# A vision transformer layer: new order of the first two groups, and their values placed in two halves

**Profiler page.** How to read it: one execution, slowest core, us unless ns; L and a number is a source line. 1 busy time by engine, 2 the same in 40 slices (tenths; PEclk the granted TensorE clock), 3 DMA queues, 4 the chain that set the end, 5 groups by cost and what they waited for, 6 DMA issues and landing times.

```text
span 216.3 us, 6104 instructions
## 1 busy us (share of the span) xinstructions
PE 204.5 (95%) x2483; PEld 185.8 (86%) x2483; DVE 134.5 (62%) x390; ACT 104.3 (48%) x252; POOL 30.2 (14%) x36
## 2 busy tenths in 40 slices
PE   7999899996879999999999999999999898999995
PEld 3777899985768999899989998999898888889994
DVE  1001776984499788948794889488945747555201
ACT  0202052561328951894289428942892585354240
POOL 9100248020013001300130013001301000111000
PEclk9999999998599999999999999999999999999999
DMA  6998771632421361341230122011300121010011
GB/s 172 355 365 259 253 239 58 180 40 54 60 117 39 33 188 45 35 149 36 48 31 0 39 49 29 5 36 45 31 3 36 39 28 11 3 41 0 2 39 55
DMA packets 35964, 17.55 MB, mean 81 GB/s; under 512 B 28256, under 2 KB 33248, under 8 KB 35936
## 3 DMA queue, kind: packets, MB, share of 16 engines
q1 hardware_dynamic: 34464, 14.77, 26.7%
q10 hardware_dynamic: 1472, 2.38, 3.5%
HBM read 13.88 MB, written 3.27 MB: 79 GB/s over the span
## 4 chain that ended last, share of the span: by engine, by line
PE 83%; DVE 8%; ACT 3%; issue 3%; DMA 1%; POOL 0%; SPq 0%; DVEq 0%; ACTq 0%
PE d L295 34%; PE mid L295 27%; PE a_ps L295 8%; PE v L295 4%; PE a_ps L419 3%; PE a_ps L396 3%; PE v L346 2%; DMA pinv_s<-pinvt 1%; PE v L347 1%; DVE st L893 1%; DVE wt_s L935 1%; ACT qZ L700 1%; ACT pT L684 1%; DVE ssum L925 1%; DVE ssub L919 1%
## 5 line engine op out<-in xcount | busy, mean ns | idle before, releaser
L1163 POOL TENSOR_TENSOR rstd<-ve,mhalf 128x2 f32<-128x2 f32 (+1 forms) x18 | 12.4, 690 | 167.5 <-DVE ve L897 167.5
L295 PE MATMUL d<-xT,win_s 128*128 128x256 f32 x210 | 27.1, 283 | 0.8 <-DVE wt_s L1022 0.4
L295 PEld LDWEIGHTS d<-xT,win_s 128*128 128x128 f32 x210 | 25.3, 188 | 2.1 <-DVE xT L911 0.6
L677 ACT ACTIVATE pexp<-ssub 128x272 f32<-128x272 f32 x16 | 6.9, 429 | 33.9 <-DVE ssub L919 33.8
L916 DVE TENSOR_REDUCE smax<-mid 128x24 f32<-128x408 f32 x16 | 9.2, 578 | 13.6 <-PE mid L295 13.6
L761 ACT ACTIVATE gl<-d,bin_s 128x256 f32<-128x256 f32 x42 | 16.5, 478 | 2.4 <-PE d L295 2.3
L295 PE MATMUL mid<-w_s,gl 128*128 128x192 f32 x96 | 17.4, 328 | 0.0
L295 PE MATMUL d<-w_s,gl 128*128 128x192 f32 x96 | 17.0, 327 | 0.0
L684 ACT ACTIVATE pT<-a_ps 102x512 f32<-102x512 f32 x15 | 9.0, 597 | 14.9 <-PE a_ps L396 14.9
L295 PEld LDWEIGHTS d<-w_s,gl 128*128 128x128 f32 x96 | 15.7, 190 | 0.1
L295 PEld LDWEIGHTS mid<-w_s,gl 128*128 128x128 f32 x96 | 15.5, 190 | 0.1
(11 more groups left out here) (138 smaller groups left out, 441.8 us busy)
## 6 DMA issues: line engine op xcount, KB each, us to landing
x_s<-xt SPq DMA_DIRECT2D x6, 768.0 KB, 6.2
wt_s<-wt SPq DMA_DIRECT2D x8, 288.0 KB, 4.4
x_s<-xt ACTq DMA_DIRECT2D x2, 768.0 KB, 5.9
v_dram<-wt_s SPq DMA_DIRECT2D x8, 192.0 KB, 2.0
vbd<-v_dram SPq DMA_DIRECT2D x96, 16.0 KB, 2.0
out_p<-wt_s SPq DMA_DIRECT2D x8, 192.0 KB, 1.9
pinv_s<-pinvt SPq DMA_DIRECT2D x8, 128.0 KB, 5.5
w_s<-w ACTq DMA_DIRECT2D x1, 576.0 KB, 3.9
```

Of the source, the lines that this page charges most:

```text
L295: return pe.matmul(out, lhsT, rhs, start=start, stop=stop)
L677: act.activation(pexp[:].rearrange("p t (c k) -> p c t k", c=HSETS)[:, 0:2], ssub[:, 1:5, :].rearrange("p (c t) k -> p c t k", c=2), ACT.E ...
L1163: pool.tensor_tensor(rstd[:, ln, at:at + n], ve[:, ln, at:at + n], mhalf[:, 0:n], ALU.pow).then_inc(pool_rstd, 1)
```

**Timings so far.**

- median of 3 runs: 216.15 us (216.11 to 218.48)
- profiled execution: 218.17 us, span 216.3 us, mean granted clock 0.984
- TensorE, matmuls: 204.5 us busy, 95% of the span
- VectorE / ScalarE / GpSimd: 62% / 48% / 14% busy
- `vbd<-v_dram`, loads issued by SyncE: 96 of 16.0 KB, median 2.0 us from issue to landing

**Task.**

```python
h = patch_embed(x, pinv, proj_weight) + proj_bias            # [128, 16, 192]
h = concatenate([cls_tok, h], axis=1)                        # [128, 17, 192]
q, k, v = split(layernorm(h) @ w_qkv + b_qkv)                # 12 heads of 16
ctx = softmax(q @ k.T / 4) @ v                               # per image and head
h = h + ctx @ w_out + b_out
h = h + gelu(layernorm(h) @ in_weight.T + in_bias) @ out_weight
```

**Modification.**

- In iteration 0 the scores of step 2 are issued ahead of `pv` of step 1 (softmax and exponential likewise on VectorE and ScalarE), and no longer at the start of iteration 1. In iteration 1 the context transposes of step 1 stand behind the transposes of the normalised group 2, and the values of group 2 are projected ahead of the context transposes of step 2.
- In iterations 1 to 5 the context transposes of the group's first step come ahead of the transposes of the second norm, where these came first (iteration 1 had that order already), with the ScalarE copies in the same order.
- The values of groups 0 and 1 are placed by 24 loads instead of 12: first those of images 0 to 7, then those of images 8 to 15, with a semaphore for each half. `pv` of the first step waits for the first half, `pv` of the second for the other.
- The store of group 1's values is issued by ScalarE instead of SyncE, and the load of group 4's pixels by SyncE, behind the placement of group 1, instead of by ScalarE.

```diff
             def place_v(g):
-                sp.wait_ge(dve_val, g + 1)
-                sp.dma_start(v_dram[g].rearrange("(t p) e -> p t e", p=P), v_tok).then_inc(v_stored, 16)
+                if g != 1:
+                    sp.wait_ge(dve_val, g + 1)
+                    sp.dma_start(v_dram[g].rearrange("(t p) e -> p t e", p=P), v_tok).then_inc(v_stored, 16)
                 if g >= 2:
                     sp.wait_ge(pe_pv, STEPS * (g - 1))
                 sp.wait_ge(v_stored, 16 * (g + 1))
-                for h in range(HH):
-                    for hf in range(2):
-                        at = hf * EH + h * DK
-                        sp.dma_start(vbd[h * NT:h * NT + NP, g % 2, :, hf, h * DK:(h + 1) * DK],
-                                     v_dram[g].rearrange("(b t) e -> t b e", t=NP)[:, :, at:at + DK]
-                                     ).then_inc(v_in[g % 2], 16)
+
+                def place(images, landed):
+                    for h in range(HH):
+                        for hf in range(2):
+                            at = hf * EH + h * DK
+                            sp.dma_start(vbd[h * NT:h * NT + NP, g % 2, images, hf, h * DK:(h + 1) * DK],
+                                         v_dram[g].rearrange("(b t) e -> t b e", t=NP)[:, images, at:at + DK]
+                                         ).then_inc(landed, 16)
+
+                if g < 2:
+                    place(slice(0, SB), v_first[g])
+                    place(slice(SB, GB), v_in[g])
+                else:
+                    place(slice(0, GB), v_in[g % 2])
...
                 if i + 1 < G:
                     place_v(i + 1)
+                if i == 0:
+                    load_x(4)
...
             def p_transposes(s):
                 if s >= 2:
-                    pe.wait_ge(act_ct, s)
+                    pe.wait_ge(act_ct, 1 if s == 2 else s)
...
             def pv(s):
-                if s % STEPS == 0:
+                if s % STEPS == 0 and g < 2:
+                    pe.wait_ge(v_first[g], 16 * 2 * HH)
+                elif s % STEPS == 0 or g < 2:
                     pe.wait_ge(v_in[g % 2], 16 * 2 * HH * (g // 2 + 1))
...
-                scores(s0)
+                if i != 1:
+                    scores(s0)
                 if i == 0:
...
                     pv(s0)
                     p_transposes(s1)
+                    scores(s1 + 1)
                     pv(s1)
                     continue
                 if i == 1:
                     c_transposes(0)
-                    c_transposes(1)
                 if prj:
                     turn_group(p)
+                if i == 1:
+                    c_transposes(1)
+                    p_transposes(s0)
...
-                p_transposes(s0)
+                if i >= 2:
+                    p_transposes(s0)
...
-                if emb and i >= 2:
-                    turn_second(d)
+                if i == 1:
+                    project_group(p, 2)
                 c_transposes(s0)
-                if not emb:
+                if i >= 2:
                     turn_second(d)
                 if emb and i >= 2:
                     project_group(p, 1)
                 if i == 1:
-                    project_group(p, 2)
                     turn_second(d)
...
-            load_x(4)
...
                 if i == 0:
                     exp(s0)
                     qk_out(p, 1)
+                    act.wait_ge(dve_val, p + 1)
+                    act.dma_start(v_dram[p].rearrange("(t p) e -> p t e", p=P), v_tok).then_inc(v_stored, 16)
...
                     c_out(s0)
+                    exp(s1 + 1)
                     c_out(s1)
...
-                if not emb or i == 1:
-                    c_out(s0)
+                c_out(s0)
                 high_2(d)
                 if emb and i >= 2:
-                    c_out(s0)
                     qk_out(p, 1)
...
                     summed = softmax_sum(s1)
+                    softmax_top(s1 + 1)
                     context(s1, summed)
+                    summed = softmax_sum(s1 + 1)
                     continue
-                softmax_top(s0)
+                if i >= 2:
+                    softmax_top(s0)
...
-                if i == 1:
-                    summed = softmax_sum(s0)
```

More of the change, by code:

```diff
@@ L184, in vit_tower @@
         v_in = [sem("v_in0"), sem("v_in1")]
+        v_first = [sem("v_first0"), sem("v_first1")]
         v_stored, vcls_stored, vcls_in = map(sem, ("v_stored", "vcls_stored", "vcls_in"))
@@ L836, in _ @@
                     high_1(p)
-                exp(s0)
+                if i >= 2:
+                    exp(s0)
                 if a >= XS and emb:
```

**Effect.** New time over old: 1.0148, so slower.

The changed kernel took 219.63 us (median of 4 executions, 218.95 to 220.34) beside 216.13 us (216.01 to 218.48) of the kernel before: a ratio of 1.0148, 95% interval 1.0097 to 1.0198. It is slower by 1.5%, and lies above the predicted range. The profiled execution took 219.75 us, span 217.9 us, mean granted clock 0.992.

What follows compares the result with a forecast made beforehand. TensorE, busy for 95% of the span, was taken as the bound. With 3.65 us of waits going, 3 to 4 us coming and the low clock staying, 216.3 us was predicted, range 211.5 to 218.5 us.

Steps and rivals of the forecast that it cites:

- the sum: Groups 0 and 1: 3.65 us of waits go, 3 to 4 us come, the low clock stays; 216.3 us predicted.
- an issue costs about the same when its bytes are halved: Value loads of groups 0 and 1 on one queue: 24 issues of 0.5 us instead of 12 of 0.58 us.
- the first half would land when all did before: Group 0's values: the first half lands at 49 to 50 us, about when all did.
- the product of step 1 would wait 3 to 4 us: Value product, at 52.04 us before, waits 3 to 4 us for the second half, landing near 55 us.
- the new order would make 3.65 us of short waits go: TensorE's waits in groups 0 and 1 go: 1.19, 0.69, 0.75 and 1.02 us, 3.65 us together.
- The first wait: TensorE's wait for the first values in group 0, 1.19 us, counted in the 3.65 us.
- the low clock would stay and so cost nothing: TensorE stays at 1.2 GHz around the waits between 50.8 and 59 us, worth about 3.4 us.
- the later groups would gain nothing: Context transposes of later groups gain nothing, since TensorE hardly waits there.

**Why the prediction missed: the wait was foreseen, the sum was wrong.**

The main cause of the outcome: placing the values of groups 0 and 1 by twice as many loads doubled the time that one queue took to issue them. The second half of group 0 landed at 56.63 us, the value product of step 1 waited 4.62 us for it, and TensorE's clock was at 1.2 GHz behind the wait. With the loads put back to 12 of 16 KB, and all the rest of the change kept, the kernel took 213.38 us, 1.5% less than the kernel before (ratio 0.9855, 0.9793 to 0.9918). With the halves alone put into the kernel before it took 222.1 us, 2.6% more (1.0258, 1.0179 to 1.0336).

From the start of the first value product (step 0) to the start of the second (step 1), and from there to the fourth (step 3), in the profiled executions; this is where the kernels differ most. "Whole loads" are 12 of 16 KB for a group, "halves" 24 of 8 KB:

| kernel | first to second, us | second to fourth, us | clock of that execution |
|---|---|---|---|
| old order, whole loads, clock fell | 2.13 | 15.54 | 0.984 |
| old order, whole loads, clock held (later transposes changed) | 2.13 | 13.36 | 1.0 |
| new order, whole loads | 2.13 | 12.62 | 1.0 |
| new order, halves (the change) | 6.74 | 13.77 | 0.992 |
| old order, halves | 5.59 | 15.99 | 0.977 |

Point by point:

- That an issue costs about the same when its bytes are halved: right. The median issue was 0.431 us for 8 KB and 0.448 us for 16 KB. 48 issues of 8 KB took 26.17 us, 24 of 16 KB 14.02 us, with the same bytes in the same 64 byte pieces. So it is the number of issues that counts here, not the bytes, and not the pieces: half as many in an issue left its length within 4%. The Trainium skill's page "Perfetto Trace Analysis", section "What 'DMA-bound' means", names such a case: where an issuing engine's track is solid with DMA slices, what the profile shows there is the making of descriptors, not the moving of data. The trace agrees as far as the solid track goes: eight issues stand one behind another from 49.98 to 54.90 us, while the DMA engines are busy for 17%.
- That the first half would land when all did before: right. The first product started at 50.03 us, and at 49.99 us with whole loads.
- That the product of step 1 would wait 3 to 4 us: right in kind, 4.62 us in size. The prediction counted 24 issues of 0.5 us, though its own rows gave 0.58 us with a stalled issue among twelve; the 24 took 13.45 us, 0.56 us each, one of them 1.44 us and one 1.61 us.
- That the new order would make 3.65 us of short waits go: this term failed most. At full clock and with whole loads the new order of groups 0 and 1 brought 0.74 us (15.49 to 14.75 us from the first product to the fourth). The first wait stayed, 1.09 us with whole loads and 0.81 us in the changed kernel. The values of group 2, projected earlier, no longer stand between the context transposes and the next transposes of step 3, and ScalarE copies the contexts of step 2 only behind the exponential of step 3, so a wait of 1.12 us came in place of one of 1.02 us.
- That the low clock would stay and so cost nothing, and that the rows could be summed up on the median: wrong. The rows were those of an execution of 218.17 us in which the clock had fallen; the median was 216.15 us. In 13 further executions the kernel before ran at a granted clock of 1.0 in six, with 215.20 to 216.51 us, and at 0.992 or less in seven, with 216.65 to 218.62 us. So the median before had little of the low clock to keep, while the changed kernel, with its long wait, was below 1.0 in all four executions (0.984 to 0.992). The prediction priced the low clock at about 3.4 us, from 50.8 to 59 us. In that trace the clock was still 1.00 from 51 to 52 us and 0.70 from 52 to 53 us; between the two traces with old order and whole loads the fall was worth 2.18 us (17.67 against 15.49 us).
- That the later groups would gain nothing, since TensorE hardly waits there: wrong. Context transposes ahead of the second norm brought 1.30 us in the changed kernel from group 2 to group 6, and 1.26 us alone. Some 0.3 us went in each of four groups. Little of it is printed as idle time, since the ends of matmuls are modelled; the distance between starts has it.

So the step that failed is the sum: 3.65 us of waits go, 3 to 4 us come, the low clock costs nothing, the later groups give nothing. Seen from an execution of the kernel before that held its clock, the halves cost 4.61 us of waiting (6.74 against 2.13 us) and 1.15 us behind it, where the clock was low (13.77 against 12.62 us); the new order gave back 0.74 us, not 3.65, and the later transposes 1.30 us. That makes 3.72 us more. On the 215.91 us that the six executions at full clock took on average it comes to 219.6 us, and 219.63 us were measured. The prediction knew each part but the last, and had too much go and too little come.

Not tried: the second half issued from another engine's queue, or the halves by six loads each. What the moved store and the moved load of pixels bring is within the 0.74 us and was not measured by itself.

**What to carry to other kernels.**

Before a transfer is split so that its first part comes sooner, look at what one issue takes on that queue and count issues, not bytes: here 12 more issues put the second part 6.6 us behind the first product's start, and the first part came no sooner. Hold the profiled execution's own time against the median before adding up its rows; if the clock fell in that one execution and not in most, a change that brings the fall to every execution pays for it. A wait that is filled gains nothing where another comes in its place: of 3.65 us of short waits 0.74 us were gained here. And where an engine looks 99% busy (39.72 of 40 us from 80 to 120 us before), compare the starts of the same instructions in two traces: 0.3 us per group went, and the busy time showed half of it (40.00 of 40 us, two groups, in the changed kernel).

**What the runs showed of the hardware that was not expected.**

- With much the same short waits, the clock sometimes falls and sometimes holds: idle times of 1.19, 0.69 and 0.75 us between 48.7 and 56 us went with a granted clock of 0.50 from 54 to 58 us in one trace, 0.86, 0.69 and 0.75 us with 1.00 in another. That the first wait's 0.33 us made the difference is not excluded, but one and the same kernel, the one before, ran at mean clocks from 0.984 to 1.0 in 13 executions. The two kernels with waits of 4.62 and 4.14 us in their traces were below 1.0 in all eight executions (0.969 to 0.992). The Trainium skill's page "TensorE: Matmul & The Clock Gate", section "What's actually happening", says of a kernel's start that the number of slow matmuls differs between runs of the same kernel. No run here shows that at the start; what differs here is a fall in the middle of the kernel.
- In the changed kernel the half clock came late: it was still 1.00 from 54 to 56 us, when TensorE did nothing, and 0.50 from 57 to 60 us, when it worked again. With the halves alone it was 0.50 from 54 to 56 us already, within the wait.
- A run of equal issues is not even: most took 0.43 us, and one of the 12 of the second half of group 0 took 1.61 us. The other kernels have such an issue too (the longest were 1.36 to 1.71 us). What holds it up the traces don't show.
